# Inverse norms of queries and keys as one power on GpSimd, and a later place for the first layer's low weights

## What was changed

The nine VectorE operations of `inv_norms` are replaced with one GpSimd operation, which raises the guarded sums to the power -0.5 held in a one-column tile, between `add_halves` and `unit_qk`. The buffer of the inverse roots is single now. In the prologue, GpSimd waits for all unit keys before the three `weights_low` of the first layer, where it waited after them.

```diff
-        rn = sb("rn", [P, 2, 2 * H])
-        ra, rb = sb("ra", [P, 2 * H]), sb("rb", [P, 2 * H])
+        rn = sb("rn", [P, 2 * H])
+        exponent = sb("exponent", [P, 1])
...
+            pool.memset(exponent[:, :], -0.5).then_inc(cleared, 1)
...
+            def inv_norms(g):
+                pool.wait_ge(ss_guarded, g + 1)
+                pool.tensor_tensor(rn[:, :], ss[:, :], exponent[:, :].broadcast_to([P, 2 * H]), ALU.pow).then_inc(inv_ready, 1)
...
             tables(0)
+            pool.wait_ge(k_unit, GROUPS)
             for j in range(PARTS):
                 weights_low(0, j)
-
-            pool.wait_ge(k_unit, GROUPS)
             pool.memset(kT[:, :, :, :], 0.0).then_inc(cleared, 1)
...
                 add_halves(g, 1)
+                inv_norms(g)
                 unit_qk(g)
...
             def square_sums(g):
                 v.wait_ge(folded, g + 1)
+                after(v, inv_ready, g)
                 v.tensor_reduce(ss[:, :], ..., AX, ALU.add).then_inc(sq_summed, 1)
             def guard_sums(g):
                 v.wait_ge(sq_summed, g + 1)
-                v.tensor_scalar(ss[:, :], ss[:, :], NORM_GUARD, None, ALU.max).then_inc(link, 1)
-
-            def inv_norms(g, steps):
-
-                after(v, k_normed, g - 1)
-                newton = list(rsqrt(rn[:, g % 2, :], ss[:, :], ra[:, :], rb[:, :]))
-                for n in steps:
-                    v.wait_ge(link, g * RSQRT_OPS + n + 1)
-                    newton[n]().then_inc(link if n + 1 < RSQRT_OPS else inv_ready, 1)
+                v.tensor_scalar(ss[:, :], ss[:, :], NORM_GUARD, None, ALU.max).then_inc(ss_guarded, 1)
...
-                if following:
-                    inv_norms(g + 1, (0,))
                 if before:
                     ffn_gated(g - 1)
-                if following:
-                    inv_norms(g + 1, (1,))
                 if this:
                     inv_sums(g)
...
```

More of the change, by code:

```diff
@@ L62 @@
 THIRD_B = -1.25 / THIRD_A
-RSQRT_OPS = 9
 COLUMN_SCALE = -27 / 1024
@@ L204, in program @@
         v_stored, v_frames = sem("v_stored"), sem("v_frames")
-        squared, rotated, added, sq_summed, link, folded, inv_ready = (
-            sem(n) for n in ("squared", "rotated", "added", "sq_summed", "link", "folded", "inv_ready"))
+        squared, rotated, added, sq_summed, ss_guarded, folded, inv_ready = (
+            sem(n) for n in ("squared", "rotated", "added", "sq_summed", "ss_guarded", "folded", "inv_ready"))
         q_normed, k_normed, q_trans, k_trans = sem("q_normed"), sem("k_normed"), sem("q_trans"), sem("k_trans")
@@ L369, in unit_qk @@
                     x = u[:, j * INNER:(j + 1) * INNER].rearrange("p (h d) -> p h d", d=DH)
-                    pool.tensor_tensor(x, x, rn[:, g % 2, j * H:(j + 1) * H].unsqueeze(2).broadcast_to([P, H, DH]), ALU.mult).then_inc(done, 1)
+                    pool.tensor_tensor(x, x, rn[:, j * H:(j + 1) * H].unsqueeze(2).broadcast_to([P, H, DH]), ALU.mult).then_inc(done, 1)
             pool_links = [0]
@@ L459, in _ @@
             act.wait_ge(x3h_trans, 1)
-            act.wait_ge(cleared, 5)
+            act.wait_ge(cleared, 6)
             for half in range(2):
@@ L807, in _ @@
             pe.wait_ge(masks_ready, 3)
-            pe.wait_ge(cleared, 5)
+            pe.wait_ge(cleared, 6)
             for g in range(-2, G + 1):
@@ L1166, in _ @@
             v.wait_ge(x_edge, 1)
-            v.wait_ge(cleared, 5)
+            v.wait_ge(cleared, 6)
             for g in (0, 1):
@@ L1173, in _ @@
                 before, this, following, staged = g >= 1, 0 <= g < G, 0 <= g + 1 < G, g + 2 < G
-                if following:
-                    inv_norms(g + 1, (0,))
                 if before:
                     ffn_gated(g - 1)
-                if following:
-                    inv_norms(g + 1, (1,))
                 if this:
                     inv_sums(g)
-                if following:
-                    inv_norms(g + 1, (2,))
                 if this:
                     output(g, 0)
-                if following:
-                    inv_norms(g + 1, (3,))
                 if before:
                     ffn_add_x(g - 1, (0,))
-                if following:
-                    inv_norms(g + 1, (4,))
                 if before:
                     ffn_add_x(g - 1, (1,))
-                if following:
-                    inv_norms(g + 1, (5,))
                 if this and staged:
                     round_x(g + 2)
-                if following:
-                    inv_norms(g + 1, (6,))
                 if this and staged:
                     rest_of_x(g + 2)
-                if following:
-                    inv_norms(g + 1, (7, 8))
                 if this:
```

## The computation

```python
def l2norm(t):
    return t / jnp.maximum(jnp.linalg.norm(t, axis=-1, keepdims=True), 1e-12)

def attn_layer(x, Wqkv, qs, ksc, Wo):
    qkv = x @ Wqkv                       # 16 heads of 64
    q, k, v = jnp.split(qkv, 3, -1)
    q = l2norm(q) * qs
    k = l2norm(k) * ksc
    ...                                  # rotary, windows of 32, softmax, values
    return out @ Wo

for i in range(DEPTH):                   # 6 layers
    x = attn_layer(shift_tokens(x), Wqkv[i], q_scale[i], k_scale[i], Wo[i]) + x
    x = ffn_layer(shift_tokens(x), ln_g[i], ln_b[i], W1[i], b1[i], W2[i], b2[i]) + x
```

## Where the time went without the edit

| what | before |
|---|---|
| time, median of 3 runs | 537.2 us (536.99 to 539.61) |
| the profiled execution | 537.95 us, span of its slowest core 535.8 us |
| cores' spans | 532.7 to 535.8 us |
| busy: PE, DVE, ACT, POOL | 413.6, 402.0, 323.2, 297.1 us |
| chain that ended last | DVE 41%, PE 25%, ACT 19%, issue 10%, POOL 1% |

### Its profile

The page is one execution under the profiler, slowest core; times in us unless marked ns, Lnnn a source line. Parts: engine busy times, 40 slices in busy tenths (PEclk is TensorE's granted clock), DMA queues, the critical chain, the costliest instruction groups (busy, mean ns, idle before and its releaser), DMA issues.

```text
span 535.8 us, 12304 instructions; the slowest of 8 cores (532.7 to 535.8 us)
## 1 busy us (share of the span) xinstructions
PE 413.6 (77%) x4595; PEld 338.5 (63%) x4595; DVE 402.0 (75%) x1014; ACT 323.2 (60%) x592; POOL 297.1 (55%) x186
## 2 busy tenths in 40 slices
PE   2643426379889899898898898897988988988784
PEld 2532314258677678677777776785776776777663
DVE  4689854684887977978868868879779788688544
ACT  2540013365685686776876866866867757758540
POOL 3087102556665657676566856676765966465300
PEclk9775755797999999999999999999999999999985
DMA  6910005414244233554244543336431641341300
GB/s 168 275 52 0 1 0 181 134 53 106 77 122 99 76 105 80 160 129 109 81 119 107 172 120 83 117 80 184 135 80 43 164 114 42 80 103 57 80 1 15
DMA packets 24057, 52.28 MB, mean 98 GB/s; under 512 B 2720, under 2 KB 6816, under 8 KB 24000
## 3 DMA queue, kind: packets, MB, share of 16 engines
q1 hardware_dynamic: 24000, 51.51, 36.0%
HBM read 40.69 MB, written 10.81 MB: 96 GB/s over the span
## 4 chain that ended last, share of the span: by engine, by line
DVE 41%; PE 25%; ACT 19%; issue 10%; DMA 2%; POOL 1%; SPq 1%; DVEq 1%; ACTq 0%
PE ps L675 8%; PE ps L747 7%; DVE tr L1044 5%; ACT kT L492 4%; DVE pr L1072 4%; DVE mx L1066 4%; ACT L496 4%; PE ps L648 4%; ACT pr L500 4%; DVE od L1086 2%; ACT sq L471 2%; DVE fg L1142 2%; DVE rn L870 2%; DMA tr<-in_x 2%; PE ps L766 2%
## 5 line engine op out<-in xcount | busy, mean ns | idle before, releaser
L1044 DVE TENSOR_TENSOR tr<-ps,tabl 128x1024 f32<-128x1024 f32 x80 | 95.9, 1219 | 75.9 <-ACT sq L471 75.9
L357 POOL TENSOR_TENSOR u<-tr 128x512 f32<-128x512 f32 x80 | 100.0, 1272 | 61.2 <-DVE tr L1044 61.1
L370 POOL TENSOR_TENSOR u<-u,rn 128x1024 f32<-128x1024 f32 x40 | 75.3, 1903 | 58.4 <-DVE rn L881 58.4
L363 POOL TENSOR_TENSOR sq<-sq 128x1024 f32<-128x1024 f32 x20 | 47.6, 2378 | 58.0 <-ACT sq L471 57.9
L648 PE MATMUL ps<-whi,xs 128*128 128x512 f32 x240 | 78.1, 408 | 0.0
L648 PE MATMUL ps<-wlo,xs 128*128 128x512 f32 x120 | 57.8, 482 | 19.3 <-issue 12.4
L511 ACT ACTIVATE od<-ps 128x512 f32<-128x512 f32 x40 | 23.9, 598 | 80.0 <-PE ps L675 80.0
L492 ACT ACTIVATE kT<-ps 64x512 f32<-64x512 f32 x80 | 47.3, 591 | 15.1 <-PE ps L675 14.1
L648 PEld LDWEIGHTS ps<-whi,xs 128*128 128x128 f32 x240 | 47.4, 197 | 7.0
L471 ACT ACTIVATE sq<-ps 128x512 f32<-128x512 f32 x80 | 45.9, 598 | 9.8 <-PE ps L648 8.1
L731 PE MATMUL ps<-vf,pT 128*32 128x128 f32 x1280 | 43.0, 275 | 10.1 <-ACT pT L505 10.1
(11 more groups left out here) (178 smaller groups left out, 846.0 us busy)
## 6 DMA issues: line engine op xcount, KB each, us to landing
vf<-v_scratch SPq DMA_DIRECT2D x80, 256.0 KB, 5.4
v_scratch<-vs SPq DMA_DIRECT2D x20, 512.0 KB, 2.6
wraw<-in_wqkv SPq DMA_DIRECT2D x18, 512.0 KB, 4.6
wo<-in_wo SPq DMA_DIRECT2D x6, 512.0 KB, 7.0
w<-in_w SPq DMA_DIRECT2D x6, 341.0 KB, 7.6
w<-in_w SPq DMA_DIRECT2D x6, 192.0 KB, 6.9
tr<-in_x SPq DMA_DIRECT2D x3, 256.0 KB, 9.5
scl<-in_scl SPq DMA_DIRECT2D x1, 768.0 KB, 13.0
```

Of the source, the lines that this page charges most:

```text
L357: pool.tensor_tensor(uh[:, j, :, :, lo], th[:, j, :, 0, :, lo], th[:, j, :, 1, :, hi], ALU.add).then_inc(added, 1)
L363: pool.tensor_tensor(sh[:, :, 0, :], sh[:, :, 0, :], sh[:, :, 1, :], ALU.add).then_inc(folded, 1)
L370: pool.tensor_tensor(x, x, rn[:, g % 2, j * H:(j + 1) * H].unsqueeze(2).broadcast_to([P, H, DH]), ALU.mult).then_inc(done, 1)
L1044: v.tensor_tensor(tr[:, c, :, :].rearrange("p s (h d) -> p s h d", d=DH), q, cs, ALU.mult).then_inc(rotated, 1)
```

## Forecast, written ahead of the run

VectorE was taken to set the pace between the row sums and the second half of `output`. 537.2 + 25 (loop) - 3.5 (2.5 prologue, 1 first norms and last tiles) gave about 558 us, range 524 to 575; slower 0.71.

## On the chip

The kernel now needs 9.1% more time.

The changed kernel takes 586.3 us (586.09 to 588.14, 4 runs) against 537.2 us: slower by 9.1%, ratio 1.0911 with a 95% interval of 1.0873 to 1.0949. The forecast was 558 us (524 to 575): the direction held, the size did not. An execution takes longer where the cores of one die run at a lower granted clock, as in seven of thirteen later ones of the kernel before (549 to 557 us) and two of the three with half the power (533.0 and 533.4 us); the times told for the other runs are of executions without it.

What follows compares the result with a forecast made beforehand.

Steps and rivals of the forecast that it cites:

- Where VectorE stood in the way: Steady loop steps: TensorE's next projection starts when `rest_of_x` lands at 311.10 us, behind eight of VectorE's nine root steps.
- The size of the power: GpSimd in the loop: 32 columns about 0.2 us, total 558 us; about 1 us would give about 541 us.
- VectorE's two operations that wait for GpSimd: Loop: `round_x` and `rest_of_x` wait for GpSimd's two multiplications; 1.4 us lost in each of 18 steps, 25 us.
- The forecast's rule: VectorE beside GpSimd: an operation whose tensors all lie in SBUF waits until the running GpSimd instruction ends.
- The strongest way to the other side: Loop: the two small operations don't wait, `rest_of_x` 1.2 us earlier, TensorE keeps 0.95 us in 18 steps; about 517 us.
- The prologue: Before the loop: three root steps skip the subtractions' wait, up to 3 x 2.02 us; moved subtractions delay others; 2.5 us kept.

## Afterwards

### Why the forecast had the direction and missed the size

The main cause of the measured loss is the length of the power on GpSimd. Raising 128x32 numbers to -0.5 takes 5.43 us there, once in each of the twenty tiles, on the way from GpSimd's additions to the unit queries (the queries times their inverse norms), which TensorE transposes. With a multiplication on half of the columns, which leaves 2.91 us of power, the kernel took 526.2 us; with the whole power 586.3 us. The direction of the forecast was luck: it came from a wait of VectorE for GpSimd that the changed kernel does not have, and the loss came from a wait of TensorE that the forecast did not price.

- **Where VectorE stood in the way: right.** The forecast began from nine small operations on VectorE that take the inverse roots, two of which wait for GpSimd's additions; it put eight of them ahead of the rounded input and its rest, which TensorE's projection needs (in the trace before, seven start ahead of the rest). With them gone and half of the power in their place, a step of the loop shrinks from 20.9 to 20.2 us. The gain was there; the whole power spends it and more.
- **The size of the power: the step that failed.** The forecast set the power at about 0.2 us, from the rate of GpSimd's additions (its terms, 537.2 + 25 - 3.5, add up to 558.7 us). A multiplication in that place does take 0.24 us; the power takes 5.43 us, 0.157 us a column. No row of the kernel before showed a power, and the forecast carried only one sentence for a longer one ("a longer one costs more again"), with no time and no room in the range, which ended at 575 us. Between 1 us, which it put at 541 us, and the 526.2 us measured with 2.91 us of power that sentence does not hold.
- **What became of those 5.43 us: a wait that the forecast left out.** In the timeline of one step the multiplications start 2.3 us later relative to the additions. Before, TensorE reached the transposes of the unit queries 0.9 us after these were ready (314.29 against 313.41 us); now it waits 1.8 to 2.9 us ahead of them in most steps, 57.6 us over the run where it was 5.1, and every step is at least 22.5 us where it was 20.9. Nineteen steps at 1.65 us are 31 us, and the loop's first tile comes 3.6 us later.
- **The clock: missed.** Ten of the steps are 23.6 to 24.1 us, since TensorE's granted clock falls to 0.5 in them behind its wait of 2.65 us or more. With twelve unused products in the wait the clock stayed at 1.00 and the time fell to 573.3 us: 13 us of the loss.
- **VectorE's two operations that wait for GpSimd: right for a short operation, wrong for the power.** The forecast had the rounding and the rest of the input wait for GpSimd's two multiplications, ready 1.4 us later. With the power replaced by a multiplication this is what happened: they took 1.36 and 1.89 us, the input was ready 1.4 us later, and the kernel took 574.8 us. That this is more than the 558 us forecast goes with TensorE's clock, whose mean is 0.93 in the fifteen steps of 23.65 us and 1.00 in the two of 22.05 us; it was not tried apart. With the power itself they run in its shadow at 0.23 and 0.29 us. The forecast's rule was that a VectorE operation with all its tensors in SBUF waits until the running GpSimd instruction ends. It is seen here for these two and for the root steps, beside additions, multiplications and subtractions; it does not hold beside the power, nor for reductions: in the kernel before, one of 128x1024 from 305.66 us took its usual 1.21 us beside additions that ran from 305.81 to 308.31 us. So the size alone would not have mended the forecast: by its own rule the power of 5.43 us, and then the first multiplication, would have held the rest of the input until 308.31 + 5.43 + 1.90 + 0.2 = 315.84 us in place of 311.10, 4.7 us in each of 18 steps and about 620 us (an estimate). The Trainium skill, in "SBUF — State Buffer" under "Who interferes with whom", says that a VectorE operation with two SBUF inputs and a GpSimd operation that reads SBUF exclude each other for the whole instruction; the multiplications agree (1.89 us for an operation of 0.29), the power does not, and the measurement decides.
- **The strongest way to the other side, 517 us if the two operations don't wait: half borne out.** In the changed kernel they don't wait, and it is slower all the same. With half of the power, 526.2 us came within 9 us of it.
- **The prologue: right in kind and size.** The forecast kept a gain of 2.5 us for moving the low weights' subtractions behind the unit keys; from the first attention's last values to the first layer's input it is 2.3 us less in the changed kernel, and 2.3 us less with the moved subtractions alone. The time with these alone could not be told from that of the kernel before (ratio 1.0007, 0.9957 to 1.0056). The subtractions do delay later steps, as was said: one small product of 0.29 us took 1.54.

In the step followed, TensorE's transposes begin at 317.15 us, as the first multiplication, of the queries, ends at 317.10 us; those of the keys follow at 319.01 us, when the second has ended too (318.95 us). A power for the queries and one for the keys, apart, were not tried.

### What to carry to other kernels

Cost an operation that the trace has never shown by a range of ten or twenty to one, and ask for each length what it meets: here 0.24 us gave 574.8 us, 2.91 us gave 526.2 and 5.43 us gave 586.3, because a short one lets GpSimd's next instructions fall on VectorE's operations and a long one delays TensorE (the 2.91 us are a power on half of the columns, with a multiplication on the others). Moving work from a busy engine to a less busy one takes it off the path only if that engine stands outside the path; GpSimd was 55% busy and sat between the additions and the unit queries. When a change makes TensorE wait, look at the granted clock behind the wait, too.

### What was unexpected of the hardware

- The power on GpSimd: 5.43 us for 128x32, 2.91 us for 128x16, against 0.24 us for a multiplication of 128x32. The Trainium skill, "GPSIMD Engine Reference", section "Elementwise — side-by-side cycle accounting", gives 4497 ns for an addition at N = 2048, some 2.2 ns an element, and nothing for the power; the multiplications of 1,024 columns in 1.90 us bear that order out (1.9 ns a column). By column the power is over eighty times as dear as these.
- While a power ran, VectorE's operations with all tensors in SBUF were not held: the rest of the input took 0.29 us in all eighteen steps in which it ran beside a power, while beside a multiplication it took 1.89 us. Why the power lets them pass was not tested.
- In the loop of the changed kernel TensorE's granted clock fell from 1.00 to 0.5 behind eleven of fourteen waits of 2.65 us and more, and behind none of the five of 1.8 us. With a multiplication in the power's place it fell behind 1.51 us of idleness too, there after 1.25 us of one-column products, so the length of the wait alone does not tell.
